# The shared expert as two more experts of 176 columns, run as 32 half tiles at the end of the routed loop

**Trace summary.** One profiled execution on the slowest core, in us unless ns is written; L12 is line 12 of the kernel. 1 busy time (PEld: TensorE's weight loads), 2 busy tenths in 40 slices (PEclk: granted clock), 3 DMA queues, 4 the chain that ended last, 5 costly groups with the idle time before them and its releaser, 6 DMA issues. The chain is left out here.

```text
span 3167.1 us, 60061 instructions
## 1 busy us (share of the span) xinstructions
PE 2804.4 (89%) x17738; PEld 2495.4 (79%) x17800; DVE 2106.4 (67%) x5096; ACT 1671.1 (53%) x4311; POOL 1602.8 (51%) x1890
## 2 busy tenths in 40 slices
PE   5999999997899608999999999599999999789980
PEld 4888888886799607888888888488888888679980
DVE  6555555555787847788887887555555555577774
ACT  4555555554544306666676676355555555454440
POOL 2534344443574856676676766233223232257567
PEclk9999999999999859999999999799999999999995
DMA  4424332123284420000000000000000000118553
GB/s 135 160 96 142 114 128 101 50 89 116 113 256 145 137 85 21 5 18 8 18 12 5 18 1 1 27 15 14 15 11 18 1 14 1 59 69 292 171 156 98
DMA packets 149675, 232.35 MB, mean 73 GB/s; under 512 B 17585, under 2 KB 123698, under 8 KB 142962
## 3 DMA queue, kind: packets, MB, share of 16 engines
q1 hardware_dynamic: 91936, 113.57, 10.6%
q0 software_dynamic: 25312, 85.55, 8.7%
q10 hardware_dynamic: 32114, 29.24, 2.7%
HBM read 134.20 MB, written 94.11 MB: 72 GB/s over the span
## 5 line engine op out<-in xcount | busy, mean ns | idle before, releaser
L575 POOL TENSOR_TENSOR f2at_e<-f2at_e,f2at_rden 128x512 f32<-128x512 f32 (+3 forms) x256 | 176.3, 720 | 479.2 <-DVE f2at_rden L1019 479.2
L575 POOL TENSOR_TENSOR f1at_e<-f1at_e,f1at_rden 128x512 f32<-128x512 f32 (+3 forms) x256 | 176.2, 718 | 367.7 <-DVE f1at_rden L1019 367.7
L575 POOL TENSOR_TENSOR aa_e<-aa_e,aa_rden 128x512 f32<-128x512 f32 (+3 forms) x256 | 214.1, 864 | 137.2 <-DVE aa_rden L1026 137.2
L848 ACT ACTIVATE f2at_e<-f2at_s_ps,f2at_nmax 128x512 f32<-128x512 f32 (+3 forms) x256 | 132.7, 525 | 126.5 <-DVE f2at_nmax L993 126.4
L848 ACT ACTIVATE f1at_e<-f1at_s_ps,f1at_nmax 128x512 f32<-128x512 f32 (+3 forms) x256 | 132.7, 525 | 126.2 <-DVE f1at_nmax L993 126.2
L993 DVE TENSOR_REDUCE f2at_nmax<-f2at_s_ps 128x1 f32<-128x512 f32 (+3 forms) x256 | 113.1, 483 | 101.0 <-PE f2at_s_ps L701 100.9
L993 DVE TENSOR_REDUCE f1at_nmax<-f1at_s_ps 128x1 f32<-128x512 f32 (+3 forms) x256 | 113.1, 483 | 100.8 <-PE f1at_s_ps L701 100.7
L1010 DVE CUSTOM_DVE_ANT_0 aa_e<-aa_s_ps,block_mask 128x384 f32<-128x384 f32 (+3 forms) x256 | 120.5, 490 | 71.2 <-PE aa_s_ps L86 62.8
L1036 DVE TENSOR_TENSOR f2at_pt_lo<-f2at_t_ps,f2at_pt_hi 128x384 fp32r<-128x384 f32 (+1 forms) x192 | 103.6, 595 | 96.3 <-ACT f2at_pt_hi L866 96.3
L1036 DVE TENSOR_TENSOR f1at_pt_lo<-f1at_t_ps,f1at_pt_hi 128x384 fp32r<-128x384 f32 (+1 forms) x192 | 103.6, 595 | 96.3 <-ACT f1at_pt_hi L866 96.3
L972 DVE SCALAR_TENSOR_TENSOR aa_relu_z<-aa_exp_z,aa_relu_z 128x512 f32<-128x512 f32 x128 | 156.2, 1220 | 5.3 <-ACT aa_relu_z L837 5.3
(11 more groups left out here) (542 smaller groups left out, 11579.2 us busy)
## 6 DMA issues: line engine op xcount, KB each, us to landing
yrows<-f1at_zero SPq DMA_DIRECT2D x21, 1792.0 KB, 9.1
wsplit<-f1at_split_cut POOLq DMA_DIRECT2D x16, 1088.0 KB
f1m_ws<-wsplit SPq DMA_DIRECT2D x16, 1088.0 KB, 7.8
f2m_ws<-wsplit SPq DMA_DIRECT2D x16, 1088.0 KB, 7.3
yrows<-f1m_yo ACTq DMA_DIRECT2D x111, 128.0 KB
yrows<-f2m_yo ACTq DMA_DIRECT2D x111, 128.0 KB
f1at_split_raw<-wraw_in POOLq DMA_DIRECT2D x18, 608.0 KB, 6.3
wshared<-f1at_split_cut POOLq DMA_DIRECT2D x2, 1088.0 KB
```

Of the source, the lines that this page charges most:

```text
L575: last = pool.tensor_tensor(w, w, rden[:, n % 2, int(linear), i:i + 1].to_broadcast([P, WIDTH[i]]), ALU.mult)
L848: last = act.activation(e[:, buf, E_AT[i]:E_AT[i] + WIDTH[i]], s_ps[:, (SU * n + unit) % S_BANKS, start:start + WIDTH[i]], ACT.Exp, bias=n ...
```

**Old kernel.**

- median of 3 runs: 3171.83 us (3165.62 to 3173.04)
- the profiled execution: 3168.69 us, span 3167.1 us
- mean granted TensorE clock: 0.953
- busy PE / PEld / DVE / ACT / POOL: 2804.4 / 2495.4 / 2106.4 / 1671.1 / 1602.8 us
- share of the span: 89% / 79% / 67% / 53% / 51%

**Computes.**

```python
x = x + 0.5 * ffn(layernorm(x));  x = x + attn(layernorm(x));  x = x + 0.5 * ffn(layernorm(x))

def ffn(x):                       # E = 16 experts, K = 6 of them per token, I = 176, SI = 352
    x = x + causal_attention(rmsnorm(x, ln1_w)) @ wo
    t = rmsnorm(x, ln2_w).reshape(-1, d)
    probs = softmax(t @ gate_w.T)
    topv, topi = top_k(probs, K)
    topv = topv / sum(topv)
    cw = zeros(T, E); cw[token, topi] += topv
    g, u = t @ eg_w, t @ eu_w     # per expert
    routed = einsum('tei,edi,te->td', silu(g) * u, ed_w, cw)
    shared = (silu(t @ sg_w.T) * (t @ su_w.T)) @ sd_w.T      # SI = 352 inner columns
    return x + routed + shared
```

**Modification.** The shared expert's 352 inner columns are cut in two and stored as experts 16 and 17 in the form of the routed ones (176 columns, split in the same way). The 16 shared rounds ahead of the loop are gone, on every engine; the routing steps stand alone there. The loop gets 32 more steps, two for each tile of 128 tokens, which take the turned tokens `hTT` as they lie in SBUF, without a gather or a transpose of rows; both halves of a tile are summed in one PSUM bank and added to `x` in one operation. Three of the 96 adds of returned rows follow on VectorE in each of these steps, from the sixth on. `hTT` is kept to the end and no longer lies under the ring, so the ring has 40 buffers (`ZG` 24 for 56). Six experts' weights are loaded ahead of the loop, not three, and a store is confirmed two steps after it was issued, not four. The pieces of code that split the weights in the attention phase ahead handle the two halves as whole experts.

```diff
 EXPERTS, TOPK, INNER, SHARED = 16, 6, 176, 352
+HALVES = SHARED // INNER
...
-ZG, YO, HOT, LANDED = 56, 4, 4, 16
+STEPS_ALL = SLOT_TILES + HALVES * TILES
+ZG, YO, HOT, LANDED = 24, 4, 4, 16
...
-RESIDENT_FIRST = 3
-RANK_AFTER, PLACE_AFTER = 4, 8
+RESIDENT_FIRST, CONFIRM_LAG, ADDS = 6, 2, 3
...
+        hTT_hi, hTT_lo = (sb(f"hTT_{s}", [P, KT, TOKENS], F32R) for s in ("hi", "lo"))
...
-            sp.wait_ge(s_down, TILES)
-            sp.wait_ge(s_added, TILES)
             sp.wait_ge(z_stored, 16 * SEQS)
             sp.wait_ge(rows_ready, 1)
             sp.wait_ge(experts_ready, 4)
-            for e in range(RESIDENT_FIRST, EXPERTS):
+            for e in range(RESIDENT_FIRST, EXPERTS + HALVES):
...
                     sp.wait_ge(x_summed, RETURNS - TILES + t + 1)
+                    sp.wait_ge(scaled, SLOT_TILES + t + 2)
...
-            pool.wait_ge(s_down, TILES)
-            pool.wait_ge(s_added, TILES)
             for i in range(TILES, SLOT_TILES):
...
-            def shared_up(t):
-                if t >= 2:
-                    pe.wait_ge(s_gated, t - 1)
-                at = slice(P * t, P * t + P)
-                for j, (banks, done) in enumerate(((S_G, s_g), (S_U, s_u))):
-                    for k in range(KT):
-                        cols = slice(2 * SHARED * k + SHARED * j, 2 * SHARED * k + SHARED * j + SHARED)
-                        last = product(pe, bank[:, banks[t % 2], 0:SHARED], hTT_hi[:, k, at], hTT_lo[:, k, at],
-                                       sh[:, 0, cols], sh[:, 1, cols], k == 0, k == KT - 1)
-                    last.then_inc(done, 1)
-
-            def shared_turn(t):
-                pe.wait_ge(s_gated, t + 1)
-                if t >= 1:
-                    pe.wait_ge(s_split, t)
-                else:
-                    pe.wait_ge(lT_copied, SEQS)
-                for c in range(3):
-                    last = pe.transpose(bank[:, S_H, P * c:P * c + P], s_h[:, t % 2, P * c:P * c + P], ident[:, :])
-                last.then_inc(s_turned, 1)
-
-            def shared_down(t):
-                pe.wait_ge(s_split, t + 1)
-                if t >= 1:
-                    pe.wait_ge(s_added, t)
-                for c in range(3):
-                    at = slice(P * c, P * c + P)
-                    cols = slice(SHARED_DN + D * c, SHARED_DN + D * c + D)
-                    last = product(pe, bank[:, S_Y, 0:D], s_hT_hi[:, t % 2, at], s_hT_lo[:, t % 2, at],
-                                   sh[:, 0, cols], sh[:, 1, cols], c == 0, c == 2)
-                last.then_inc(s_down, 1)
...
+            def down_parts(i, e, out, first, last):
+                product(pe, out, hT_hi[:, i % 2, 0:P], hT_lo[:, i % 2, 0:P], ws[:, e, 2 * KT * INNER:EXPERT_HI],
+                        ws[:, e, EXPERT_HI + 2 * KT * INNER:2 * EXPERT_HI], first, False)
+                pe.matmul(out, hT_lo[:, i % 2, P:2 * P], ws[:, e, 2 * EXPERT_HI:EXPERT_ALL], start=False, stop=False)
+                pe.matmul(out, hT_hi[:, i % 2, P:2 * P], ws[:, e, 2 * EXPERT_HI:EXPERT_ALL], start=False,
+                          stop=last).then_inc(down_done, 1)
+
             def down(i, slot):
-                e = bass.ds(slot, 1)
                 pe.wait_ge(h_split, i + 1)
                 if i >= 2:
                     pe.wait_ge(scaled, i)
-                out = bank[:, R_Y[i % 2], 0:D]
-                product(pe, out, hT_hi[:, i % 2, 0:P], hT_lo[:, i % 2, 0:P], ws[:, e, 2 * KT * INNER:EXPERT_HI],
-                        ws[:, e, EXPERT_HI + 2 * KT * INNER:2 * EXPERT_HI], True, False)
-                pe.matmul(out, hT_lo[:, i % 2, P:2 * P], ws[:, e, 2 * EXPERT_HI:EXPERT_ALL], start=False, stop=False)
-                pe.matmul(out, hT_hi[:, i % 2, P:2 * P], ws[:, e, 2 * EXPERT_HI:EXPERT_ALL], start=False,
-                          stop=True).then_inc(down_done, 1)
+                down_parts(i, bass.ds(slot, 1), bank[:, R_Y[i % 2], 0:D], True, True)
+
+            def shared_up(i):
+                t, half = divmod(i - SLOT_TILES, HALVES)
+                pe.wait_ge(w_ready, 16 * (EXPERTS + half + 1))
+                pe.wait_ge(gated, i - 1)
+                s, at = (EXPERTS + half) % W_SLOTS, slice(P * t, P * t + P)
+                for k in range(KT):
+                    cols = slice(2 * INNER * k, 2 * INNER * k + 2 * INNER)
+                    low = slice(EXPERT_HI + 2 * INNER * k, EXPERT_HI + 2 * INNER * k + 2 * INNER)
+                    last = product(pe, bank[:, R_U[i % 2], 0:2 * INNER], hTT_hi[:, k, at], hTT_lo[:, k, at],
+                                   ws[:, s, cols], ws[:, s, low], k == 0, k == KT - 1)
+                last.then_inc(up_done, 1)
+
+            def shared_down(i):
+                t, half = divmod(i - SLOT_TILES, HALVES)
+                q = SLOT_TILES + t
+                pe.wait_ge(h_split, i + 1)
+                if half == 0:
+                    pe.wait_ge(scaled, q)
+                down_parts(i, (EXPERTS + half) % W_SLOTS, bank[:, R_Y[q % 2], 0:D], half == 0, half == HALVES - 1)
...
-            shared_up(0)
-            for t in range(TILES):
-                if t + 1 < TILES:
-                    shared_up(t + 1)
-                shared_turn(t)
-                if t >= 1:
-                    shared_down(t - 1)
-                if t == RANK_AFTER:
-                    rank()
-                if t == PLACE_AFTER:
-                    turn_table()
-                if t > PLACE_AFTER:
-                    place_tokens(2 * (t - PLACE_AFTER) - 2)
-                    place_tokens(2 * (t - PLACE_AFTER) - 1)
-            shared_down(TILES - 1)
-            place_tokens(TILES - 2)
-            place_tokens(TILES - 1)
+            rank()
+            for t in range(HOT):
+                place_tokens(t)
+            turn_table()
+            for t in range(HOT, TILES):
+                place_tokens(t)
             pe.wait_ge(experts_ready, 4)
-            pe.wait_ge(s_split, TILES)
-            pe.wait_ge(s_added, TILES)
             pe.wait_ge(rows_ready, 1)
             where, held = {}, []
             turn_z(0)
-            for i in range(SLOT_TILES + 3):
+            for i in range(STEPS_ALL + 3):
                 if i < SLOT_TILES:
                     if i % PACKED == 0:
                         n = i // PACKED
@@ -1624,29 +1583,21 @@
                     where[i] = nc.s_assert_within(
                         (ready & 15) - 1, 0, W_SLOTS - 1,
                         skip_runtime_bounds_check_because="tile_rows packs a slot below W_SLOTS, plus 1, in these bits")
-                if 0 <= i - 2 < SLOT_TILES:
+                if 0 <= i - 2 < STEPS_ALL:
                     turn_h(i - 2)
                 if i + 1 < SLOT_TILES:
                     turn_z(i + 1)
                 if i < SLOT_TILES:
                     up(i, ready, where[i])
-                if i >= 3:
+                elif i < STEPS_ALL:
+                    shared_up(i)
+                if i >= 3 + SLOT_TILES:
+                    shared_down(i - 3)
+                elif i >= 3:
                     down(i - 3, where.pop(i - 3))
...
-            shared_silu(0)
-            for t in range(TILES):
-                if t + 1 < TILES:
-                    shared_silu(t + 1)
-                shared_hi(t)
-                if t >= PLACE_AFTER:
-                    name_tokens(2 * (t - PLACE_AFTER))
+            for t in range(0, TILES, 2):
+                name_tokens(t)
             act.wait_ge(experts_ready, 4)
             act.sem_inc(stored_tiles, 1)
             z_high(0)
-            for i in range(SLOT_TILES + 5):
-                if 0 <= i - 2 < SLOT_TILES:
+            for i in range(STEPS_ALL + 2):
+                if i == SLOT_TILES + 5:
+                    for late in range(SLOT_TILES - CONFIRM_LAG, SLOT_TILES):
+                        confirm_store(late)
+                if 0 <= i - 2 < STEPS_ALL:
                     h_high(i - 2)
                 if i + 1 < SLOT_TILES:
                     z_high(i + 1)
-                if i >= 5:
+                if 0 <= i - 5 < SLOT_TILES:
                     store_out(i - 5)
-                if i < SLOT_TILES:
+                if i < STEPS_ALL:
                     gate_silu(i)
-                if i >= 5 + YO:
-                    confirm_store(i - 5 - YO)
-            for i in range(SLOT_TILES - YO, SLOT_TILES):
-                confirm_store(i)
+                if 0 <= i - 5 - CONFIRM_LAG < SLOT_TILES - CONFIRM_LAG:
+                    confirm_store(i - 5 - CONFIRM_LAG)
...
-            def shared_gate(t):
-                dve.wait_ge(s_u, t + 1)
-                dve.wait_ge(s_silu, t + 1)
-                if t >= 2:
-                    dve.wait_ge(s_turned, t - 1)
-                dve.tensor_tensor(s_h[:, t % 2, 0:SHARED], bank[:, S_U[t % 2], 0:SHARED], s_silu_t[:, t % 2, :],
-                                  ALU.mult).then_inc(s_gated, 1)
-
-            def shared_low(t):
-                dve.wait_ge(s_hi, t + 1)
```

(174 more changed lines are left out.)

**Forecast.** VectorE's routing chain and token placing set the loop's start, TensorE bounds the loop, returns the tail. Two phases, each 15 us gained less 6.5 lost, take 17 us off 3171.8: 3154 us, range 3128 to 3188.

**After the run.** The edit hardly moved the run time (+0.22%).

| | before | after |
|---|---|---|
| median of 9 runs | 3171.83 us | 3178.6 us |
| ratio, 95% interval | | 1.0022 (1.0012 to 1.0031) |
| span of the profiled execution | 3167.1 us | 3182.1 us |
| mean granted clock | 0.953 | 0.949 |

The change makes the kernel 0.22% slower. The forecast was 3154 us, 0.6% faster. The two profiled executions lie 15.0 us apart, more than the medians' 6.8; what follows finds where those 15 us are, stretch by stretch, and the runs behind it give the sizes by timed ratios.

The account below looks back on a forecast made before the run.

Parts of the forecast that it names:

- Ahead of the loop: Before the routed loop, each phase: removing the shared rounds gains 15 us, not 68, as shared TensorE work only hid.
- the chain that set the end: Ahead of the loop: VectorE's routing, slots ready at 2800.9 us, then token placing to 2844.7 us, sets the loop's start.
- The loop keeps its work: Routed loop: TensorE-bound at 2.06 us a tile and keeps its work, so no loss was counted.
- The tail: Behind the loop: 32 half tiles move in and the smaller ring delays returns; 86.5 us becomes about 93, 6.5 longer.
- the gathers: Tail, GpSimd: 40 returns fetched before the first add; 56 more at 1.26 to 1.35 us take 71 to 76 us.
- the first add: Tail, VectorE: the first add of returned rows comes some 6 us after the routed work.
- The last part: End of the tail, after the gathers: landing, add and store take 11 us.
- VectorE's pace: Tail: about 2.1 us a half tile with three adds, 66 us in all, against 57 us on TensorE.
- The strongest way to slower: Tail: adds between half tiles hold gathers, 1.66 us each; tail grows 24 us, whole kernel takes 3190 us; slower overall 0.23.

**Why the forecast of a gain was wrong.**

The forecast counted 15 us a phase gained ahead of the routed loop, nothing lost in the loop, and 6.5 us a phase lost in the tail behind it, in sum 17 us faster. Measured by the traces, the first term was right (15.6 and 17.7 us), the second, put at nothing, was a loss of 8.3 and 8.7 us, and the third was 15.6 and 13.8 us, more than twice what was forecast. The two misses are about equal, 16 to 17 us each over both phases.

**The main cause of the outcome.** The gain of moving the shared expert, 15.6 and 17.7 us a phase, was eaten by two settings that changed along with it. By the traces the larger is the ring of gathered rows, cut from 72 to 40 buffers to make room in SBUF: with 57 buffers, paid for with two slots for weights, the changed kernel went from a ratio of 1.0022 to 0.9934, and the kernel before, with nothing changed but a ring of 40, went to 1.0065. The other is the confirming of stores two steps after their issue in place of four: with four put back the changed kernel took 3163.3 us, ratio 0.9960. With 57 buffers and four steps together it took 3135.69 us, ratio 0.9870, 1.3% faster than the kernel before. In the traces the 57 buffers made the tail 13.0 and 15.9 us shorter and the four steps made the loop 10.5 and 9.7 us shorter; the intervals of the timed ratios alone would not tell which is the larger.

**Ahead of the loop: right.** The forecast took the time not from the 61 us that TensorE was busy there but from the chain that set the end: VectorE's routing steps up to the slots, then the placing of tokens. That the shared work mostly ran hidden behind this chain was right: in the second phase TensorE was busy 74.1 us in this stretch before and 26.7 us after, 47 us less, and 15.6 us of time came back. The two parts were near the forecast too: from the first norm until the slots are ready 31.8 us passed in place of 41.6 (9 us less forecast), and from there to the first gather 38.0 in place of 43.8 (5 to 6 less forecast).

**"The loop keeps its work": the step that failed.** It does keep its work, but not its time: 230.9 and 230.1 us for 222.6 and 221.4. The step looked at what TensorE has to do and left out that ScalarE, which is idle half the time, works through its stream in order. A wait for a store stands in this stream between two copies that TensorE needs. With two steps of 2.0 us between issue and confirm, the store was now and then not down, six times in the second loop, 11.6 us in total, longest 3.3 us. With four steps and nothing else changed there was no such wait in the second loop, and the loop took 220.4 us. The diff shows the change of this distance, and the forecast gave it no price. This step turned the sign: with four steps put back, and a tail as long as in the changed kernel (98.5 and 101.7 us), the kernel was 0.4% faster than before.

**The tail: the mechanism right, the size off.** The forecast had that only 40 returns could be fetched ahead and that 56 gathers then set the end. The term mis-sized most was the gathers: priced at 1.26 to 1.35 us each, 71 to 76 us in all, they took 1.46 us on average in the second phase, 80.4 us from the first to the last, since those issued while a group of three adds runs on VectorE stretch to as much as 1.9 us. The other was the first add. It came 14.6 us behind the last routed `zT_hi`, for it follows the first half tiles (7.4 us in the kernel before); the forecast had about 6 us from the end of the routed work, which makes some 12.8 us from that copy, and the first freed gather came 0.8 us later still. The last part, from the last gather to the end of the kernel, took 11.3 us where 11 were forecast. So the tail grew by 15.6 and 13.8 us and not by 6.5. VectorE's pace of 2.1 us a half tile with three adds was right (from 3112.08 to 3116.18 us two steps take 4.1 us), but it set the pace only for the first half of the tail.

**The half tiles themselves cost almost nothing.** With 57 buffers the tail holds all 32 half tiles and lasts 84.0 and 83.4 us, where the kernel before took 81.4 and 85.5 us for the returns alone. In the second of these tails TensorE is busy 68.5 us of 83.4, and in the kernel before it was busy 6.1 us of 85.5: the work of the half tiles fills a stretch in which TensorE had been idle. That was what the move could bring, and the small ring hid it.

**The strongest way to slower, as named,** was that adds hold up gathers throughout, 1.66 us each, and 3190 us. The direction was that one: slower, and by gathers. Their mean was 1.46 us, half of the lengthening from 1.26 to 1.66 us, and the waits for stores in the loop, without which the kernel was faster, were no part of it.

What is not settled: how far the gathers' stretching by adds is a cost of its own. It is there in all six kernels and no run took it away. No run changed alone the two weight slots given up for the 57 buffers or the six experts loaded ahead; the loop shows no cost of either. The 2.4 us that the profiled execution of the changed kernel lost before the first expert phase are not explained either; the other kernels start that phase 1.9 to 4.5 us later than the kernel before, among them the one with the ring alone, which changes nothing there. And the traces give less than the timed runs: with 57 buffers and four steps the profiled execution is 24.8 us shorter than that of the kernel before, the median 37.6 us shorter than the median beside it. Where the rest lies is open.

**What to carry to other kernels.**

When a change moves work into a stretch where an engine is idle, list what was given up to make room for it (buffers, slots, distance between issue and wait) and price each of these by itself; here the move with 57 buffers and four steps brings 1.3%, and a ring of 40 with two steps in their place cost 1.5 points. A ring that lets one engine run ahead is worth most just before the consumer starts late: count how many transfers are left at the first use, since these are what the tail has to wait for; here 56 gathers at 1.46 us each. An engine at half load can hold up the one at full load by a single wait in its stream, so put a confirm of a DMA as many steps behind its issue as the buffers allow.

**What the runs showed of the hardware.**

A gather issued by GpSimd takes 0.95 us alone. While VectorE adds rows (two inputs in SBUF, output in SBUF, 0.48 us each) back to back, one gather lasted 18.3 us in the kernel before and 13.95 us in the one with the small ring, and ended 0.84 us behind the run of adds: in the kernel before VectorE's adds ran without a gap from 3081.18 us to 3102.23 us, and the long gather from 3084.77 to 3103.07 us. The first two gathers issued within that run, at 3081.79 and 3083.18 us, took only 1.09 and 1.28 us, and no run shows why they passed. In the changed kernel, with three adds and then other work, a gather issued while the adds ran took up to 1.91 us, and one issued between two groups 0.96 to 0.98 us. In the changed kernel from 3134.55 us on, where the adds come as the rows land, no gather took more than 1.20 us.

By the Trainium skill, "SBUF — State Buffer", section "Who interferes with whom", a VectorE instruction with two SBUF inputs contends with a GpSimd instruction that reads SBUF, and the port pair that the two share is an exclusive lock. The traces agree that these adds hold up the gather, though no run shows that the port is the cause; they show in addition that a run of adds can hold it far longer than one instruction, 18.3 us for adds of 0.48 us.

A 128 KB store from ScalarE's queue, mostly down within two steps of 2.0 us, was six times late in the second loop, by up to 3.3 us. Five of these waits ended between 2873 and 2973 us, where gathers, stores and weights together moved 223 to 254 GB/s, and the sixth at 2975 us; from there to the end of the loop, at 113 to 157 GB/s, there was none. In the two changed kernels with four steps VectorE waited 2.6 to 7.1 us a phase for stores, at most 2.6 us at a time.
